# Projecting the second graph convolution's table inside the slice attention's second pass

## What was changed

The second convolution's table is projected before it is gathered, in the same pipeline as the attention's second pass; the first convolution is not touched.

- *Pass, TensorE.* The attended output uses two banks (6 and 7) instead of four. In the same loop each tile is transposed (`turn`, two instructions, banks 0 and 1) seven turns after its attended output and projected (two f32 matmuls, banks 2 to 5) two turns later.
- *Pass, VectorE.* `row` gives way to `ln_apply` (the normalised row into XS), and `scaled` is new: projected row times dinv, from PSUM into ACC. The scales of a group take four small operations instead of three. The loop has 39 turns instead of 35.
- *Pass, ScalarE.* A copy from PSUM into XT for each tile; high and middle parts follow four and six tiles later.
- *After the pass, VectorE* adds the bias times sqrt(deg) to each of the 25 rows of ACC, ahead of the memset that releases the b2 load.
- *Loop.* `sums_turned` and `sums_projected` of the second convolution go. ScalarE takes relu(dinv x sum) in place (`chunk_relu`), VectorE adds it to X from SBUF. Stages 1 to 6 become 0 to 5; LONG stays.
- *Sync queue.* The load of W moves ahead of the reload of the slice weights; the loads for the third convolution wait for the end of the pass's projections instead of the loop's.

```diff
 # SP
+            sp.wait_ge(sem("g1_mm"), NS)
+            sp.dma_start(wg[:, :, 0:D], a["L2_gnn_W"].rearrange("(b p) c -> p b c", p=P)).then_inc(sem("ld_wg"), 16)
             sp.wait_ge(sem("a1_mm"), BODY + SLOTS)
...
-            sp.wait_ge(sem("g1_mm"), NS)
-            sp.dma_start(wg[:, :, 0:D], a["L2_gnn_W"].rearrange("(b p) c -> p b c", p=P)).then_inc(sem("ld_wg"), 16)
             store_parts("g2")
...
-            sp.wait_ge(sem("g2_mm"), NS)
+            sp.wait_ge(sem("g2_mm"), AHEAD + NT)
 # TensorE, pass
+                def attended(n):
+                    if n > 1:
+                        pe.wait_ge(sem(f"{st}_out"), n - 1)
                     for b in range(4):
-                        mm = pe.matmul(PB[4 + n % 4][:, 0:D], SWT[:, n * 512 + b * P:n * 512 + (b + 1) * P], MM[:, b * D:(b + 1) * D],
+                        mm = pe.matmul(PB[6 + n % 2][:, 0:D], SWT[:, n * 512 + b * P:n * 512 + (b + 1) * P], MM[:, b * D:(b + 1) * D],
                                        start=(b == 0), stop=(b == 3))
                     mm.then_inc(sem(f"{st}_y"), 1)
+                def projected(n):
+                    pe.wait_ge(sem("xt"), tiles_before("g2") + AHEAD + n + 1)
+                    pe.wait_ge(sem("rows"), rows_before("g2") + AHEAD + max(0, n + 1 - 4))
+                    for b in range(KB):
+                        mm = pe.matmul(PB[2 + n % 4][:, 0:D], XT[:, b * CW + n % CH * P:b * CW + (n % CH + 1) * P],
+                                       WG[:, b * GW:b * GW + D], start=(b == 0), stop=(b == KB - 1))
+                    mm.then_inc(sem("g2_mm"), 1)
...
+                for i in range(NT + CH + 4):
+                    k = i - CH - 2
+                    if i < NT:
+                        attended(i)
+                    if 0 <= k < NT:
+                        turn("g2", k // CH, k % CH)
+                    if 0 <= k - 2:
+                        projected(k - 2)
 # TensorE, loop
-                    turn_now, project_now = at_stage(g, 0, BEGIN), at_stage(g, 1, BEGIN)
-                    fresh, last = at_stage(g, 2, BEGIN), at_stage(g, 6, BEGIN)
-                    two, three, four = (at_stage(g, o, BEGIN) for o in (3, 4, 5))
+                    fresh, last = at_stage(g, 1, BEGIN), at_stage(g, 5, BEGIN)
+                    two, three, four = (at_stage(g, o, BEGIN) for o in (2, 3, 4))
...
-                        sums_projected("g2", project_now, 2, 4, 5)
...
-                        sums_turned("a2", "g2", turn_now, 3, 4)
 # ScalarE, pass
+            def project_parts(st):
+                for n in range(NT + 6):
+                    if n < NT:
+                        if n % CH == 0:
+                            root(st, n // CH)
+                        act.wait_ge(sem(f"{st}_mm"), AHEAD + n + 1 - CH)
+                        to_xt(st, n // CH, n % CH)
+                    if 0 <= n - 4 < NT:
+                        act.wait_ge(sem("rows"), rows_before(st) + AHEAD + n - 3)
+                        act.activation(SPLIT[:, (n - 4) * W3:(n - 4) * W3 + D], tile(ACC, n - 4, D, ROW), ACT.Copy).then_inc(sem(f"{st}_hi"), 1)
...
 # ScalarE, loop
+            def chunk_relu(st, j):
+                act.load(rows_at[0:len(STEPS[j])], CHK[0:1, STEPS[j][0]:STEPS[j][-1] + 1])
+                act.wait_ge(sem(f"{st}_acc"), BODY + min(DONE_AT[j] * GRP, SLOTS))
+                for t in range(len(STEPS[j])):
+                    c = act.snap(rows_at[t], min_val=0, max_val=NT - 1)
+                    acc = ACC[:, ds(c * ROW, D)]
+                    act.activation(acc, acc, ACT.Relu, scale=DINV[:, ds(c, 1)]).then_inc(sem(f"{st}_relu"), 1)
...
 # VectorE, pass
+                def scaled(t):
+                    v.wait_ge(sem(f"{st}_mm"), AHEAD + t + 1)
+                    v.tensor_scalar(tile(ACC, t, D, ROW), PB[2 + t % 4][:, 0:D], DINV[:, t:t + 1], None, ALU.mult).then_inc(sem("rows"), 1)
...
-                for i in range(NT + CH + 5):
+                for i in range(NT + CH + 9):
                     k = i - CH - 1
                     if i < NT:
                         added(i)
-                    if 0 <= k - 4:
-                        low(k - 4)
+                    if 0 <= k - 4 < NT:
+                        scaled(k - 4)
+                    if 0 <= k < NT:
+                        if k % CH == 0:
+                            own_scale(st, k // CH)
+                        ln_apply(st, k // CH, k % CH, False)
                     if i < NT:
                         stats(i)
-                    if 0 <= k - 2 < NT:
-                        rest(k - 2)
-                    if 0 <= k < NT:
-                        if k % CH == 0:
-                            scaled_rows(st, k // CH)
-                        row(k)
+                    if 0 <= k - 8:
+                        low(k - 8)
+                    if 0 <= k - 6 < NT:
+                        rest(k - 6)
 # VectorE, after the pass
+            line.step(v, v.tensor_tensor(T1[:, :], DEG[:, :], DINV[:, :], ALU.mult))
+            for t in range(NT):
+                line.mark(v.scalar_tensor_tensor(tile(ACC, t, D, ROW), CSTB[:, 5 * D:6 * D], T1[:, t:t + 1], tile(ACC, t, D, ROW), ALU.mult, ALU.add))
 # VectorE, loop
+                    v.wait_ge(sem("a2_relu"), STEPS[j][-1] + 1)
+                    for c in tiles_of(j):
+                        line.mark(v.tensor_tensor(xtile(c), xtile(c), ACC[:, ds(c * ROW, D)], ALU.add))
...
-                fresh, one, two, three, four, last = (at_stage(g, o + 1, BEGIN) for o in range(6))
+                fresh, one, two, three, four, last = (at_stage(g, o, BEGIN) for o in range(6))
```

52 lines of the change are left out of this document (20 added, 32 removed).

## What the kernel has to compute

```python
# layer 1, feed-forward: slice attention; its last product, added to x
out_x = einsum('bhgc,bhng->bhnc', out_slice, slice_weights)
x = x + out_x.reshape(N, INNER) @ W_out + b_out
# layer 2, graph convolution on the normalised rows of x
xw   = layernorm(x) @ W
deg  = segment_sum(ones, dst) + 1            # self loop
dinv = rsqrt(deg)
agg  = segment_sum(xw[src] * dinv[src] * dinv[dst], dst) + xw * dinv * dinv
x    = x + relu(agg + b)
# layer 2, feed-forward: top 2 of 8 experts for each node
x    = x2 + sum_e combine[:, e] * (gelu(h @ w1[e] + b1[e]) @ w2[e] + b2[e])
```

## Where the time went without the edit

| | us |
|---|---|
| median of three runs | 2666.04 (2664.79 to 2672.12) |
| profiled execution, own time | 2665.69 |
| its span, first to last instruction | 2664.0 |
| busy: TensorE, VectorE, GpSimd, ScalarE | 2162.6, 1656.6, 1359.7, 558.6 |
| mean granted TensorE clock | 0.875 |

### Profiler output for the unedited kernel

One profiled execution on the slowest core, in us unless ns is written; L12 is line 12 of the kernel. 1 busy time (PEld: TensorE's weight loads), 2 busy tenths in 40 slices (PEclk: granted clock), 3 DMA queues, 4 the chain that ended last, 5 costly groups with the idle time before them and its releaser, 6 DMA issues.

```text
span 2664.0 us, 35849 instructions
## 1 busy us (share of the span) xinstructions
PE 2162.6 (81%) x10864; PEld 1619.8 (61%) x10865; DVE 1656.6 (62%) x4554; ACT 558.6 (21%) x1127; POOL 1359.7 (51%) x1352
## 2 busy tenths in 40 slices
PE   3579956888877868259999989986999999973997
PEld 3457755555545526247777767775777777761776
DVE  5875436676756646557667676656777777775343
ACT  3523300111111111112222223232111111110331
POOL 7211047777777600477766666302777777752000
PEclk9789968999999977679999989997888888886999
DMA  6200133444434321655544444202333333321000
GB/s 193 63 25 12 41 97 102 118 110 117 113 108 112 99 100 34 206 153 149 142 130 123 134 131 121 69 9 84 102 104 107 104 107 106 106 78 36 10 20 19
DMA packets 118629, 252.73 MB, mean 95 GB/s; under 512 B 35507, under 2 KB 61485, under 8 KB 118494
## 3 DMA queue, kind: packets, MB, share of 16 engines
q0 software_dynamic: 70816, 206.43, 28.1%
q1 hardware_dynamic: 44462, 44.67, 5.3%
q10 hardware_dynamic: 3216, 0.01, 0.1%
HBM read 229.33 MB, written 21.43 MB: 94 GB/s over the span
## 4 chain that ended last, share of the span: by engine, by line
PE 40%; POOL 26%; DVE 14%; issue 12%; DMA 3%; ACT 3%; DVEq 2%; SPq 1%; ACTq 0%; POOLq 0%
POOL BIG L453 25%; PE PB L826 6%; PE PB L837 4%; PE PB L592 3%; PE PB L559 3%; PE PB L644 3%; PE PB L547 3%; DVE ACC L1684 3%; PE PB L586 2%; PE PB L641 2%; PE PB L666 2%; DMA BIG<-table,SRCI 2%; PE PB L703 1%; PE PB L667 1%; DVE X L1923 1%
## 5 line engine op out<-in xcount | busy, mean ns | idle before, releaser
L453 POOL DMA_INDIRECT BIG<-table,SRCI x832 | 840.8, 1011 | 498.4 <-issue 246.4
L453 POOL DMA_INDIRECT BIG<-parts,SRCI x416 | 417.3, 1003 | 360.8 <-DMA parts<-BIG 177.2
L1684 DVE TENSOR_TENSOR ACC<-ACC,PB 128x256 f32 x832 | 348.9, 419 | 369.9 <-PE PB L644 154.4
L963 PE MATMUL PB<-BIG,WA 128*128 128x264 f32 x832 | 329.5, 497 | 31.6 <-DVE BIG L2055 23.9
L641 PE MATMUL PB<-BIG,OH 128*128 128x256 f32 x832 | 248.1, 428 | 103.9 <-DMA BIG<-table,SRCI 57.2
L644 PE MATMUL PB<-BIG,OH 128*128 128x256 bf16 x1248 | 179.8, 286 | 82.0 <-DMA SW<-in_L_ffn_b 46.9
L641 PEld LDWEIGHTS PB<-BIG,OH 128*128 128x128 f32 x832 | 153.7, 206 | 133.3 <-DMA BIG<-table,SRCI 65.0
L826 PE MATMUL PB<-XT,WA 128*128 128x256 f32 (+1 forms) x832 | 212.1, 407 | 0.6 <-ACT HT L1189 0.6
L644 PEld LDWEIGHTS PB<-BIG,OH 128*128 128x128 bf16 x1248 | 124.2, 102 | 128.8 <-issue 49.4
L2085 DVE TENSOR_TENSOR ACC<-ACC,PB 128x264 f32 x416 | 176.5, 424 | 37.3 <-PE PB L963 25.6
L837 PE MATMUL PB<-WB,HT 128*128 128x256 f32 x800 | 188.4, 380 | 0.0
(11 more groups left out here) (452 smaller groups left out, 3300.0 us busy)
## 6 DMA issues: line engine op xcount, KB each, us to landing
BIG<-table,SRCI POOLq DMA_INDIRECT x832
BIG<-parts,SRCI POOLq DMA_INDIRECT x416
table<-ACC SPq DMA_DIRECT2D x10, 660.0 KB, 3.4
swtab<-HT SPq DMA_DIRECT2D x25, 256.0 KB, 2.4
BIG<-swtab SPq DMA_DIRECT2D x25, 256.0 KB, 4.0
parts<-BIG SPq DMA_DIRECT2D x5, 960.0 KB, 4.0
X<-in_x SPq DMA_DIRECT2D x1, 3072.0 KB
out<-X SPq DMA_DIRECT2D x4, 640.0 KB
```

Source lines behind the costliest of these rows:

```text
L453: g.indirect_dma_start(out=ring[:, k * width:(k + 1) * width], out_offset=None, in_=rows, in_offset=bass.IndirectOffsetOnAxis(ap=SRCI[:, n ...
L963: pe.matmul(PB[k % 4][:, 0:ROW], OH4[:, (q * GRP + k) * P:(q * GRP + k + 1) * P], G[:, (q * GRP + k) * ROW:(q * GRP + k + 1) * ROW], start ...
L1684: v.tensor_tensor(dst, dst, bank[:, k % 2 * D:(k % 2 + 1) * D], ALU.add).then_inc(sem(f"{st}_acc"), 1)
```

## A guess before measuring

The prediction took TensorE to bound the sums-and-experts loop, and the pass's bound to shift from VectorE to TensorE. Terms 23 - 49 - 6.7 = -32.7 us gave 2633 us, range 2619 to 2647 (2612 to 2655 eight times in 10).

## Timing with the edit

| us | before | after |
|---|---|---|
| median (four runs each) | 2668.35 (2664.79 to 2672.12) | 2630.39 (2625.77 to 2634.37) |
| profiled execution / its span | 2665.69 / 2664.0 | 2625.77 / 2624.1 |

The account below looks back on a forecast made before the run.

Parts of the forecast that it names:

- Its likeliest case: Whole kernel: the forecast of 2633 us, own range 2619 to 2647, chance 0.63.
- pass: Attention's second pass: TensorE becomes the bound at 2.96 us per tile, last low part later by 23 us (+12 to +35).
- seam, bias rows "hidden": Between pass and loop: 11 us of VectorE bias rows hidden before the b2 load, so nothing; 11 us if not.
- one group earlier, at the front: Loop's start: experts begin one group after their chunk's sums instead of two, saving 10.0 us.
- the same, given back: Loop: the four pairs of that group are done later, at most 0.82 us each, costing 3.3 us.
- projection out of the loop: Loop: projection and transposes leave TensorE, 4.2 us per two-tile step, 49 us saved in all; 36 from below.
- a bound for a lost clock dip: First group of each loop step: if shorter steps lost its 1.2 GHz time, 20 us more would go; not in the sum.
- Relu on ScalarE at nothing: Loop: two relus replace scaled copies and PSUM copies on ScalarE, no added table load, no change in time.
- The bound for the other choice: Loop, relu on VectorE instead: two more operations of about 0.4 us on the busier engine, sum left alone.
- the clock stayed at 1.00: Rival, pass: TensorE's clock falls to 1.2 GHz as matmuls alternate banks; 2707 us, chance 0.05.
- VectorE holds one of the shortened groups: Rival, loop: VectorE holds the shortened groups, 3.1 us saved per step, 43 in all; 2646 us, chance 0.13.
- The gathers do not set the pace: Rival, loop: gathers at 40 us per step set the pace, first four steps' 17 us lost; 2650 us, chance 0.07.

Follow-up runs that it names:

- two of the runs without the hold: Changed kernel with the 25 bias-row additions left out, 2623.94 us; changed kernel with the bias row read from a PSUM bank, 2623.39 us.

## Review

### Why the prediction was right

Its likeliest case came true. Of its terms the pass and the front were about right; the seam and the loop were mis-sized, with opposite signs, so that part of the closeness is luck. The time came nearer (2630 against 2633 us) than the change itself (38 us by the medians and 39.9 by the spans, not 32.7), since the forecast started from three runs with a median of 2666.04 and the four have one of 2668.35. The terms:

| step of the prediction | forecast | measured |
|---|---|---|
| pass | +23 | +22.9 |
| seam, bias rows "hidden" | 0 | +4.4 to +5.4 |
| one group earlier, at the front | -10.0 | -11.7 |
| the same, given back | +3.3 | -1.4 |
| projection out of the loop | -49 | -55.7, of which -10.3 clock |
| behind the loop, and the pass's start | 0 | +1.6 |
| sum, against the span | -32.7 | -39.9 |

The pass is the last low part's +22.9; the group earlier is the run that undoes it; the seam is what these two leave of the first hidden matmul's +15.6 (15.6 - 22.9 + 11.7 = 4.4), and 5.0 and 5.4 by two of the runs without the hold; the projection is the loop's -57.1 less the -1.4.

- *Pass.* Right in its mechanism (TensorE becomes the bound; VectorE has room; two banks are enough). Its sum came out so close because two errors nearly cancel. The last attended tile was added at 1091.7, not 1094.3: a tile took 2.81 us, not 2.96, since the rows of the third convolution's projection were a little dear. The drain behind it took 22.0 us, not 19.8; where the 2.2 went was not tried.
- *Seam.* "Bias rows [...] hidden" is the step that failed. It asked who waits for VectorE, found the b2 load, and that was rightly far off. It did not ask whom VectorE keeps from working: GpSimd's first gather, which nothing in the program makes wait for VectorE. The bound it named, 11 us if not hidden, holds the 5 us. The Trainium skill, "SBUF — State Buffer", Who interferes with whom, has the rule: a VectorE instruction with two SBUF inputs contends with a GpSimd instruction that reads SBUF, one with at most one SBUF input, outside VectorE's two-port modes, does not. The runs agree (6.55 us with both in SBUF, 0.94 with one in PSUM).
- *One group earlier.* 10.0 us at the front was 11.7 by the run that undoes it. The 3.3 us back did not appear.
- *Projection out.* The steps lost the projection's groups as the rows of the four groups had said (45.4 us without the clock, of 49); beyond that half of the 20 us came that the prediction kept as a bound for a lost clock dip. It was right to name it and wrong to give it nothing: five of eleven dips went.
- *Relu on ScalarE at nothing.* Right; no table load was added (each function's count is as before). The bound for the other choice was not: by its Rules for kernel authors the Trainium skill, "ScalarE: Activation LUTs", puts relu on VectorE, for its speed per element in bf16. Here the data are f32, and that costs some 27 us. VectorE's mean of 34 us in a step of 45 hides a stretch of 11.5 us in which it is busy 10.1.

The rivals: the clock stayed at 1.00 in the steady pass with banks in alternation (0.94 over the whole pass; in the drain TensorE waits twice for VectorE, 1.7 us each). The kernel of which the Trainium skill, "TensorE: Matmul & The Clock Gate", A second HAM failure mode, tells idles briefly between its groups of matmuls while it cycles through banks, and its clock swings. Here TensorE was busy all 50.0 us, so the run does not contradict the page. The prediction took the banks alone for the rule; they alone did not bring the swing. VectorE holds one of the shortened groups by under 0.5 us (10.05 against 9.53, with a wait for VectorE of 0.23 in it). The prediction's sign for this rival was weak: of the 10.59 us of that group before, TensorE was idle in 0.22. The gathers do not set the pace, but at 42 us of 44 they are the next to do so, nearer than the 40 of 45.6 that the prediction worked out. Of the signs that it named, the step (45.3 us in the mean of ten), the like groups and the last low part came; TensorE's first pair came 20.6 us behind the first gather, not 25.

### What to carry to other kernels

Price a new block of VectorE work by whom it locks out, not only by who waits for its result: beside GpSimd's indirect gathers, operations with two SBUF inputs stop them, and moving one operand to PSUM frees them at the cost of one copy. Ask of every wait that is added or removed ahead of a run of TensorE work what it does to the clock of that run, since here added operations of 10 us cost over twice that, in waits and in stretches at the lower clock. Before moving work out of an engine's way, check on which side of the awaited operation it stands. When an engine shows 75% busy in a stretch, look for the turn where it is near 100% before putting "a little more" on it.

### What the runs showed of the hardware

A gather that starts beside a row of VectorE operations with two SBUF inputs gets in between no two of them: the 25 follow each other without a gap in the trace, one every 0.4 us, and the gather took 6.55 us, until 0.8 us after the last. GpSimd then goes on at 0.94 to 0.95 apart from single ones beside the one-hots. And while GpSimd was held, a load on the sync queue ran faster: the small b1 load took 6.41 us, against 10.54 with the gathers running beside it, and 10.16 where VectorE's operations ran beside it too but held no gather.
